# K weight loaded in four blocks behind two x tiles, and K of tiles 0 and 1 multiplied ahead of V of tile 0

## The edit

The K weight is loaded as four 256 KB blocks, each with its semaphore, behind x tiles 0 and 1; x tiles 2 and 3 come behind V's weight, then the K and V bias rows and the rotation tables. The down scale row and the output bias row are loaded after all x tiles of the second chunk. The squares of K are waited for block by block. Tiles 2 and 3 are normalised later on VectorE, and their low parts are made by GpSimd. On TensorE the order becomes K0, transposes of tile 2, K1, sum of V's squares, V0, transposes of tile 3, V1. In the diff the pieces are, in order: the ring, the loads, GpSimd's start, ScalarE's start, VectorE's K/V loop, VectorE's start, TensorE's start.

```diff
+KV_START = [("k", 0, 0), ("k", 0, 1), ("v", 0, 0), ("v", 0, 1)] + KV_TILES[0][4:]
-        LOW_BY_VECTOR = range(2 * TPC)
+        LOW_BY_VECTOR = [0, 1] + list(range(TPC, 2 * TPC))
...
-            for t in range(4):
-                load_x(t)
-            load_piece(0)
+            load_x(0)
+            load_x(1)
+            for k in range(KC):
+                sp.dma_start(raw[:, 0, k, :], raw_source(PIECES[0])[:, k, :]).then_inc(k_landed[k], 16)
             load_piece(1)
+            load_x(2)
+            load_x(3)
+            load_rows(((bk_row, b_k), (bv_row, b_v)), kv_rows_landed)
+            sp.dma_start(cost[:, :, :], cos_t).then_inc(table_t_landed, 16)
+            sp.dma_start(sint[:, :, :], sin_t).then_inc(table_t_landed, 16)
+            load_x(TPC)
             load_piece(2)
             for dst, src in ((gs, gate_s), (us, up_s), (bq, b_qc)):
                 sp.dma_start(dst[:, :], src).then_inc(small_landed, 16)
-            for row, src in ((bk_row, b_k), (bv_row, b_v), (ds_row, down_s), (bo_row, b_out)):
-                sp.dma_start(row[:, :], src.rearrange("(a e) -> a e", a=1).broadcast_to([P, D]))\
-                    .then_inc(small_landed, 16)
-            for t in range(TPC, 2 * TPC):
+            for t in range(TPC + 1, 2 * TPC):
                 load_x(t)
-            sp.dma_start(cost[:, :, :], cos_t).then_inc(table_t_landed, 16)
-            sp.dma_start(sint[:, :, :], sin_t).then_inc(table_t_landed, 16)
+            load_rows(((ds_row, down_s), (bo_row, b_out)), out_rows_landed)
...
-            for step in range(TPC + 1):
-                norm_step(0, step)
+            rsqrt_var(0)
+            rsqrt_var(1)
+            rsqrt_var(2)
+            xn_low(2)
+            rsqrt_var(3)
+            xn_low(3)
+            for t in range(TPC):
+                shift_of(t)
...
             evacuate_turned(0)
+            evacuate_turned(1)
+            weight_high(("k", 0))
             xn_high(2)
-            evacuate_turned(1)
+            sum_squares(("v", 0))
+            evacuate_turned(2)
+            weight_high(("v", 0))
             xn_high(3)
-            sum_squares(("v", 0))
-            weight_high(("k", 0))
-            evacuate_turned(2)
             evacuate_turned(3)
-            weight_high(("v", 0))
...
-                    take_k(t)
+                    if t == 0:
+                        dve.wait_ge(kv_rows_landed, 16 * 2)
+                        take_k(0)
+                        take_k(1)
+                    elif t > 1:
+                        take_k(t)
...
-                    if t == 2:
+                    if t == 3:
                         take_bias_bound()
...
-            for step in range(TPC):
-                norm_step(0, step)
-            normalise(TPC - 1)
+            statistics(0)
+            normalise(0)
+            statistics(1)
+            xn_low(0)
+            normalise(1)
             sum_squares(("k", 0))
+            xn_low(1)
             add_squares("k")
-            xn_low(TPC - 2)
+            statistics(2)
+            piece_scale("k")
+            weight_low(("k", 0))
+            normalise(2)
             sum_squares(("v", 0))
-            piece_scale("k")
-            xn_low(TPC - 1)
             add_squares("v")
-            weight_low(("k", 0))
+            statistics(3)
             piece_scale("v")
+            normalise(3)
             weight_low(("v", 0))
...
             sum_partitions("k")
+            kv_product("k", 0)
             transposes(2)
+            kv_product("k", 1)
+            sum_partitions("v")
+            kv_product("v", 0)
             transposes(3)
-            sum_partitions("v")
+            kv_product("v", 1)
```

More of the change, by code:

```diff
@@ L78 @@
                + [("down", 1, t) for t in range(TPC)] + [("out", 1, t) for t in range(TPC)])
-RING_B = [KV_TILES[0] + KV_TILES[1] + UP_BLOCKS + RING_B_REST,
+RING_B = [KV_START + KV_TILES[1] + UP_BLOCKS + RING_B_REST,
           KV_TILES[0] + UP_BLOCKS + KV_TILES[1] + RING_B_REST]
@@ L205, in build @@
         raw_landed = [sem(f"raw_landed{n}") for n in range(NRAW)]
+        k_landed = [sem(f"k_landed{n}") for n in range(KC)]
         small_landed = sem("small_landed")
+        kv_rows_landed = sem("kv_rows_landed")
+        out_rows_landed = sem("out_rows_landed")
         table_t_landed = sem("table_t_landed")
@@ L294, in raw_of, with wait_raw @@
             return raw[:, PIECE[key] % NRAW, :, :]
-        def wait_raw(eng, key):
-            eng.wait_ge(raw_landed[PIECE[key] % NRAW], 16 * (PIECE[key] // NRAW + 1))
+        def wait_raw(eng, key, k0=0, k1=KC):
+            n = PIECE[key]
+            if n == 0:
+                for k in range(k0, k1):
+                    eng.wait_ge(k_landed[k], 16)
+            else:
+                eng.wait_ge(raw_landed[n % NRAW], 16 * (n // NRAW + (n % NRAW > 0)))
         def raw_source(key):
@@ L341, in load_piece, with load_rows @@
                 sp.dma_start(raw[:, n % NRAW, :, :], raw_source(PIECES[n])).then_inc(raw_landed[n % NRAW], 16)
+            def load_rows(rows, landed):
+                for row, src in rows:
+                    sp.dma_start(row[:, :], src.rearrange("(a e) -> a e", a=1).broadcast_to([P, D]))\
+                        .then_inc(landed, 16)
             def load_xf(t):
@@ L505, in residual @@
                 if t == 0:
-                    pool.wait_ge(small_landed, 16 * 7)
+                    pool.wait_ge(out_rows_landed, 16 * 2)
                 pool.wait_ge(x_shifted, t + 1)
@@ L560, in sum_squares @@
             def sum_squares(key):
-                wait_raw(act, key)
                 for k in range(2 if key in SPLIT_SQUARES else KC):
+                    wait_raw(act, key, k, k + 1)
                     nc.scalar.activation(squares_place(key)[:, k, :], raw_of(key)[:, k, :], ACT.Square,
@@ L760, in sum_squares @@
             def sum_squares(key):
-                wait_raw(dve, key)
                 for k in range(2, KC):
+                    wait_raw(dve, key, k, k + 1)
                     w = raw_of(key)[:, k, :]
@@ L973, in take_down @@
             def take_down(j):
+                if j == 0:
+                    dve.wait_ge(out_rows_landed, 16 * 2)
                 for t in range(TPC):
@@ L1032, in take_out @@
                             .then_inc(out_ready, 1)
-            for step in range(TPC):
-                norm_step(0, step)
-            normalise(TPC - 1)
+            statistics(0)
[3 more added lines that the diff above has]
+            normalise(1)
             sum_squares(("k", 0))
+            xn_low(1)
             add_squares("k")
-            xn_low(TPC - 2)
+            statistics(2)
+            piece_scale("k")
+            weight_low(("k", 0))
+            normalise(2)
             sum_squares(("v", 0))
-            piece_scale("k")
-            xn_low(TPC - 1)
             add_squares("v")
-            weight_low(("k", 0))
+            statistics(3)
             piece_scale("v")
+            normalise(3)
             weight_low(("v", 0))
-            dve.wait_ge(small_landed, 16 * 7)
+            dve.wait_ge(small_landed, 16 * 3)
             row_scales()
@@ L1144, in products, with kv_product @@
                 return last
-            def kv_tile(t):
[L1147 to L1162, removed]
+            def kv_product(w, t):
+                j, c, n = t // TPC, (t % TPC) * P, "kv".index(w)
+                pe.wait_ge(xt_ready, t + 1)
+                dst = fill_b(w, j, t % TPC)
+                e = (1 + n) * D
+                for k in range(KC):
+                    hi, lo = xt_hi[:, j % 2, k, c:c + P], xt_lo[:, j % 2, k, c:c + P]
+                    if t == 0:
+                        pe.wait_ge(w_lo_ready, KC * n + k + 1)
+                    last = products(dst[:, :], [(hi, wi_hi[:, k, e:e + D]), (hi, wi_lo[:, k, e:e + D]),
+                                                (lo, wi_hi[:, k, e:e + D])], k == 0, k == KC - 1)
+                last.then_inc(b_full, 1)
+            def kv_tile(t):
+                kv_product("k", t)
+                kv_product("v", t)
             def gate_up(j):
@@ L1246, in _ @@
                     for t in range(TPB):
-                        kv_tile(t)
-                        if t == 1:
+                        if t >= 2:
+                            kv_tile(t)
+                        if t == 2:
                             sum_partitions("scales")
```

## The computation

```python
xn = layernorm(x)                                   # (2, 1024, 512)
Q, K, V = split(xn @ W_in.T + b_in)
K = rope(K); Q = rope(Q)
A = sum over tokens of (K / |K|) * V                # one row per batch
s = (A * Q) @ W_out.T + b_out + xn
gate = silu((xn @ fp8(gate_w)) * gate_scale)
up = (xn @ fp8(up_w)) * up_scale
g = silu(((gate * up) @ fp8(down_w)) * down_scale)
out = x + s * g
```

## Baseline

| what | value |
|---|---|
| time, median of three | 491.47 us |
| the profiled execution | 490.96 us, span 489.4 us |
| TensorE (matmul) busy | 435.3 us, 89% |
| VectorE / ScalarE / GpSimd busy | 271.6 / 198.6 / 201.7 us |
| mean granted clock of TensorE | 0.978 |
| first K matmul starts | 21.38 us |
| K high parts on ScalarE start | 16.53 us |
| K sum over partitions, on TensorE | 13.57 us |
| TensorE busy, 80 to 90 us / 90 to 100 us | 0.95 us / 4.73 us of 10 |
| TensorE busy, 100 to 110 us / 110 to 120 us | 10.00 us / 5.21 us of 10 |
| TensorE busy, 130 to 140 us | 10.00 us of 10 |
| first scale of the feed-forward part, VectorE | 83.51 us |
| low part of one x tile on VectorE | 0.69 us |
| four squares of a weight piece on ScalarE, then two scalings | 24.98 to 28.56 us |

### Its profile

The page is one execution under the profiler, slowest core; times in us unless marked ns, Lnnn a source line. Parts: engine busy times, 40 slices in busy tenths (PEclk is TensorE's granted clock), DMA queues, the critical chain, the costliest instruction groups (busy, mean ns, idle before and its releaser), DMA issues.

```text
span 489.4 us, 5846 instructions
## 1 busy us (share of the span) xinstructions
PE 435.3 (89%) x2076; PEld 201.7 (41%) x2084; DVE 271.6 (56%) x476; ACT 198.6 (41%) x380; POOL 201.7 (41%) x272
## 2 busy tenths in 40 slices
PE   0599985295999879999999999999999999999996
PEld 0344432142444434444444444444444444444442
DVE  5799997978797465633133447534430453341416
ACT  3867546554577251454431012454111503333510
POOL 5069998231255053420551586220884430002700
PEclk9999999598999989999999999999999999999999
DMA  8940222162051016000000700000000031000002
GB/s 289 338 147 1 87 86 86 25 233 86 11 197 52 1 45 213 1 1 0 3 21 6 231 0 1 0 1 1 1 0 1 0 111 62 1 1 1 1 0 86
DMA packets 15389, 29.75 MB, mean 61 GB/s; under 512 B 1536, under 2 KB 1536, under 8 KB 15360
## 3 DMA queue, kind: packets, MB, share of 16 engines
q1 hardware_dynamic: 15360, 29.38, 18.1%
HBM read 25.18 MB, written 4.19 MB: 60 GB/s over the span
## 4 chain that ended last, share of the span: by engine, by line
PE 72%; DVE 2%; ACT 1%; issue 1%; ACTq 0%; DVEq 0%
PE ring_b L1143 30%; PE ring_a L1143 23%; PE ring_b L1199 9%; PE ring_b L1198 8%; PE turn L1118 1%; DVE kv_or_y L1012 1%; ACT fu_hi L615 1%; ACT xt_lo L557 0%; ACT xt_hi L556 0%; PE ring_a L1210 0%; PE sums L1138 0%; DVE gate_work L941 0%; DVE yy L1023 0%; ACT kv_or_y L667 0%; DVE yy L1027 0%
## 5 line engine op out<-in xcount | busy, mean ns | idle before, releaser
L609 ACT ACTIVATE gate_work<-ring_a,ngs 128x512 f32<-128x512 f32 x48 | 32.9, 686 | 108.7 <-PE ring_a L1143 108.7
L1143 PE MATMUL ring_a<-xt_hi,wg 128*128 128x512 f16 x192 | 74.7, 389 | 1.0 <-ACT gate_work L609 1.0
L1143 PE MATMUL ring_a<-xt_lo,wg 128*128 128x512 f16 x192 | 74.5, 388 | 0.0
L1199 PE MATMUL ring_b<-wd,fu_lo 128*128 128x512 bf16 x192 | 72.8, 379 | 0.5
L1143 PE MATMUL ring_b<-xt_hi,wu 128*128 128x512 f16 x192 | 72.8, 379 | 0.0
L1143 PE MATMUL ring_b<-xt_lo,wu 128*128 128x512 f16 x192 | 72.8, 379 | 0.0
L1198 PE MATMUL ring_b<-wd,fu_hi 128*128 128x512 bf16 x184 | 69.7, 379 | 0.0
L947 DVE TENSOR_TENSOR fu_lo<-gate_work,fu_hi 128x512 f16<-128x512 f32 x36 | 24.9, 692 | 68.1 <-ACT fu_hi L615 68.1
L1143 PE MATMUL ring_b<-wi_hi,xt_hi 128*128 128x512 f16 x128 | 49.0, 383 | 1.2 <-DVE kv_or_y L893 1.2
L1143 PE MATMUL ring_b<-wi_lo,xt_hi 128*128 128x512 f16 x128 | 49.0, 383 | 0.0
L1143 PE MATMUL ring_b<-wi_hi,xt_lo 128*128 128x512 f16 x128 | 49.0, 383 | 0.0
(11 more groups left out here) (129 smaller groups left out, 780.8 us busy)
## 6 DMA issues: line engine op xcount, KB each, us to landing
x_in<-x SPq DMA_DIRECT2D x16, 256.0 KB, 3.9
raw<-x SPq DMA_DIRECT2D x16, 256.0 KB, 2.8
out<-yy SPq DMA_DIRECT2D x16, 256.0 KB, 2.3
raw<-w_in_t SPq DMA_DIRECT2D x3, 1024.0 KB, 7.7
raw<-gate_w SPq DMA_DIRECT2D x3, 1024.0 KB, 5.8
raw<-up_w SPq DMA_DIRECT2D x3, 1024.0 KB, 5.2
raw<-down_w SPq DMA_DIRECT2D x3, 1024.0 KB, 5.3
raw<-w_out_t SPq DMA_DIRECT2D x1, 1024.0 KB, 5.3
```

The source lines that it names most:

```text
L609: nc.scalar.activation(silu_g[:, n % 2, :], ring_a[at_a("gate", j, i) % NA][:, :], ACT.Silu, scale=ngs[:, i:i + 1]).then_inc(silu_ready, 1)
L1143: last = pe.matmul(dst, lhs, rhs, start=start and n == 0, stop=stop and n == len(terms) - 1)
L1199: last = pe.matmul(dst[:, :], fu_lo[:, i, c:c + P], wd[:, i, :], start=False, stop=(i == IB - 1))
```

## Forecast, written ahead of the run

VectorE and GpSimd, nearly gapless from 30 to 82 us, were taken to bound the stretch; GpSimd's first norm slips 3.3 us, about 0.6 comes back: 491.5 + 2.7 = 494.2 us, 491.3 to 496.0 in 8 of 10 cases.

## On the chip

Run time went up by 0.97%.

The changed kernel takes 496.03 us (median of four runs, 495.14 to 496.42), the one before 491.28 us beside it. The ratio is 1.0097, with a 95% interval of 1.0079 to 1.0114: the change costs 4.75 us. The range of the prediction ended at 496.0, and its step was 2.7 us.

A forecast was written before the change was run, and what follows sets the result against it.

The forecast's parts named there:

- An earlier K product is worth nothing by itself: Start-up: TensorE does not bound this stretch; what counts is when GpSimd gets through its first rotation.
- V's sum is late because it stands behind K0, the transposes of tile 2 and K1: TensorE start-up: sum of V's squares put at 23.5 us where VectorE read it at 21.56, plus 2.
- Nothing was added for VectorE behind V's low parts: VectorE start-up: no added time there; the forecast went from V's sum through ScalarE's four V passes, ending near 27.
- GpSimd's first norm slips by 3.3 us and 0.6 us of it comes back: First rotation: norm from 32.1 to about 35.4 us; taking K1 early and less contention give back about 0.6.
- Nothing behind the loop absorbs the shift: After the K/V loop: both saturated engines carry the remaining 2.7 us to the first feed-forward scale, fully kept.
- Nothing behind it adds: Rest of the kernel: 491.5 + 2.7 = 494.2 us, with no further term behind the first feed-forward scale.
- The rival, in which V's scale comes no later than before and the time falls to 489.8 us: Start-up: VectorE holds everything, K's chain is 3 us earlier, two low parts leave VectorE; faster by over 0.2% given 0.15.
- The loads: Start-up: K's scale comes some 3 us forward, as K lands earlier and its high parts no longer wait behind V's squares.

The follow-up runs named there:

- three traces of the old start-up: Kernel before (491.39 us beside these runs), and the same with two (492.39 us) or six (493.77 us) dummy VectorE passes ahead of its K/V loop.

## Afterwards

### Why the prediction was right about the direction and too small

The main cause of the outcome is the late scale of V, which starts the K/V loop of VectorE and GpSimd late. In the new order TensorE sums V's squares only behind two K products (K0 and K1), and VectorE waits 2.99 us for that sum. With V's sum put ahead of K1 on TensorE and nothing else moved, the changed kernel went from 496.03 to 492.98 us; against the kernel before beside each, its cost fell from 4.75 to 2.07 us. The kernel before, with nothing but 2.77 us of dummy work ahead of that loop, lost 2.4 us.

The step that failed is the size of the shift, and the path that gave it. The prediction put it at 2.7 us: GpSimd's first norm, the small operation behind its first rotation of K, slips by 3.3 us, and 0.6 us comes back. What was measured is larger: against the one trace of before the norm slipped by 4.59 us and the first sum of the feed-forward part by 3.74; against three traces of the old start-up that sum came 4.4 us late. The bullets take its parts in turn.

- *An earlier K product is worth nothing by itself.* Right. The first K matmul started at 15.59 us instead of 21.38, and VectorE's first pass of the loop still moved from 29.38 to 32.85, since it stands in the queue behind all the preparation of V.
- *V's sum is late because it stands behind K0, the transposes of tile 2 and K1.* Right, and the run with the sum ahead of K1 shows it. The size was put at 2 us. The two first traces have 2.3 (21.56 to 23.85); three traces of each order have 2.9 (means of 20.87 and 23.79). The landmark came from one execution in which K's weight landed late: ScalarE's first square of K began at 10.32 us there, and at 9.01 and 9.35 in two more traces of the same start-up.
- *Nothing was added for VectorE behind V's low parts.* A term was missing from the sum here. The first small product there took 1.15 us instead of 0.16 while GpSimd made the low part of tile 3 (27.96 to 29.42). With tile 3 moved ahead of V's preparation it took 0.16 again, in both kernels that had this move, and 1.15 in the three that did not. The Trainium skill, in "SBUF — State Buffer", section "Who interferes with whom", says that a VectorE instruction with two SBUF inputs contends with a GpSimd instruction that reads SBUF, and that the later one blocks. The trace agrees: the product began at 28.29 and ended at 29.44, with GpSimd's pass.
- *GpSimd's first norm slips by 3.3 us and 0.6 us of it comes back.* The norm slipped by 4.59 us (32.11 to 36.70). Wrong in size, and in the path behind it. The sum let the norm slip through ScalarE alone: tile 3, the first gate piece, the square of K0. What moved the whole loop was VectorE's queue, whose first pass came 3.47 us late for the most part by the two terms above, and the rotation with it, by 3.48. ScalarE held only the norm, for 0.87 us more. Its evacuation of tile 3 started at 31.45 (I had it end near 31), behind V0 on TensorE. V0 ran from 27.20 to about 30.5 at the half clock (0.63 us for a matmul that takes 0.38 at the full clock), after TensorE had idled for 2.73 us. What came back behind the norm was 0.85 us, so 3.74 us were left at the first feed-forward sum, where 2.7 was predicted. With V's sum ahead of K1 the norm waited for ScalarE not at all, and the loop from its first pass to that sum took 53.59 us (54.22 changed, 53.95 before), so the new order of the loop by itself gives back 0.36.
- *Nothing behind the loop absorbs the shift.* Nearly right: 3.74 us at the first feed-forward sum, 3.29 at the third.
- *Nothing behind it adds.* That was taken for granted, and the profiled execution added 1.62 us: 48 matmuls of the first output product took 13.46 us instead of 11.84, since the granted clock stayed at half for 6 us instead of 2.8. The run with V's sum ahead of K1 had it too (13.48 us). Those with tile 3 moved (12.08 alone, 12.17 with both) and with the loads of before (11.82) did not. The idle time ahead of the product was the same 5.62 us, so the length of the slow stretch is not a fixed cost of the change. The 4.4 us by which the first feed-forward sum comes late against three traces of the old start-up leave about 0.3 us of the median of 4.75 us for it; no run measures that part by itself.
- *The rival, in which V's scale comes no later than before and the time falls to 489.8 us.* It failed at its condition: V's scale came 2.3 to 2.9 us later. It was right that VectorE holds the start of the loop.
- *The loads.* They were given a share in bringing K forward. With the old order of x and K put back, K's sum was still read at 12.89 us (12.91 changed). So it did not come forward by being loaded ahead of x tiles 2 and 3. That run kept the new order of the work and the load in four blocks, and no run divides these two.

What is left open: with V's sum ahead of K1 and tile 3 prepared ahead of V, the kernel took 492.86 us, still 1.95 us (0.9 to 2.9) above before. Its first feed-forward sum, at 83.74, is 1.1 us behind the mean of the three traces of the old start-up, with V's sum 1.2 us behind theirs (22.11 against 20.87). The mean clock does not explain the rest: its four executions at a mean granted clock of 0.978 took 492.25 us on average, and the eleven of the kernel before at that clock 490.5. What the other part of 0.9 us is, if it is more than noise, no run shows.

### What to carry to other kernels

Before work is pulled forward on an engine that has idle time, look at what else is in its queue behind it: a 0.3 us matmul that releases a scale is worth more than 2.6 us of products that nobody waits for. Where two saturated engines run a loop in lockstep, the time of its first pass is what the whole start-up has to be judged by, and a dummy delay ahead of it tells what a microsecond there is worth. A landmark that hangs on a load needs more than one trace: V's sum lay at 20.26, 20.79 and 21.56 us in three traces of the same code, a spread of half of what was predicted.

### What the runs showed of the hardware

The same kernel gets different clocks from one execution to the next. Over 34 executions of the kernel before, the mean granted clock lay between 0.968 and 0.978; the 11 at 0.978 took 490.5 us on average, the 10 at 0.968 took 492.2 us. That is 1.7 us, over a third of what the change cost, with no line of code different. Within an execution it shows as a longer stretch at 1.2 GHz after an idle one, as in the first output product, and in the time between the first and the third feed-forward sum: 39.57 to 40.96 us in four traces with a mean clock of 0.968, 38.59 to 39.04 in four with 0.972 to 0.978. The Trainium skill, in "TensorE: Matmul & The Clock Gate", section "What's actually happening", says that the throttled state is the default and activity releases it, and that the moment of release depends on a monitor that does not start with the kernel. The traces agree with this: after equal idle times of 5.62 us the half clock lasted 2.8 us in one kernel and 6 us in another. The monitor itself is in no trace.
